# The interpolated MLP weight in eight staged units, and the third K tile's maximum ahead of the scaling of image 1

### Which function is being tuned?

```python
def attention(x):                         # x: (16, 512, 1024), after _ln_c
    q, k, v = split(einsum('dc,bcn->bdn', w_qkv, x))     # 8 heads of 64
    k = softmax(k, axis=-1)               # over the 1024 tokens
    q = softmax(q, axis=-2)               # over the 64 channels of a head
    qv = einsum('bhct,bhdt->bhcd', q, v)
    out = einsum('bhcd,bhdn->bhcn', qv, k)
    return einsum('dc,bcn->bdn', w_proj, out) + b_proj

def ffn(t):                               # t: (16, 1024, 512), after _ln_t
    ll, lh, hl, hh = haar_dwt2(t)         # ll: (16, 512, 256)
    ll_up = interp_linear_last(ll, 512)   # 256 channels to 512
    h = gelu(ll_up @ fc1_w.T + fc1_b, approximate=False)  # 2048 hidden
    ll_new = h @ fc2_w.T + fc2_b
    return haar_idwt2(ll_new, lh, hl, hh)
```

### Which lines change?

The first maximum of image 0's K tile 2 is taken ahead of the scaling of image 1's first half, and no taps stand ahead of it any more. `fc_staged` is loaded in eight units (one tile of rows of one quarter, four rows each, so that rows 2 and 3 are loaded twice) through two buffers. The taps of unit 0 now stand ahead of the first residual of image 0, those of units 1 and 2 beside the other residuals, and those of units 3 to 7 in chunks 1, 3, 5, 6 and 7 of image 1; none are left among image 1's K tiles. The last two splits of `w1` on ACT and the last K low part on POOL move by some places. GpSimd's second channel sum of image 1 moves from chunk 6 to chunk 5, and its sums of image 0's last two quarters wait for the first quarter's low part. In the scale of the projection weights one of four dependent steps is left out (the factor 512 is added to the exponent at the end), and ACT bounds one half of the query weight by a sum of absolute values where DVE took the maximum. The buffers of the reciprocal square root's first guess are halved, with waits for their use (not shown below).

```diff
...
 QUARTERS = 4
 QH = HID // QUARTERS
+UNITS = QUARTERS * MT
 DEPTH = 3
...
+TAP_SLOT = (1, 3, 5, 6, 7)
...
-        fc1_st = sb("fc1_staged", [P, ROWS, QH])
+        fc1_st = sb("fc1_staged", [P, 2, TAPS, QH])
...
-            for n in range(QUARTERS):
-                if n:
-                    sp.wait_ge(tap, n * MT * (TAPS - 1))
-                sp.dma_start(fc1_st[:, :, :], fc1_dram[:, :, n * QH:n * QH + QH]).then_inc(fc1_in, 16)
+            for u in range(UNITS):
+                n, m = divmod(u, MT)
+                if u >= 2:
+                    sp.wait_ge(tap, (u - 1) * (TAPS - 1))
+                sp.dma_start(fc1_st[:, u % 2], fc1_dram[:, 2 * m:2 * m + TAPS, n * QH:n * QH + QH]).then_inc(fc1_in[u % 2], 16)
...
             def first_sum(q):
                 pool.wait_ge(x0_in[q], 16)
+                pool.wait_ge(xlo0, 2)
                 add(pair0[:, q], xb[:, 0, 0:2, first_part(q)], xb[:, 0, 2:4, first_part(q)],
                     ALU.add).then_inc(added0[q], 1)
...
-                if t in (3, 6):
+                if t in (3, 5):
                     pool.wait_ge(x1_in, 16)
-                    channel_pair(n1, xb[:, 1, :, :], t // 3 - 1)
-                    channel_sum(n1, t // 3 - 1)
+                    channel_pair(n1, xb[:, 1, :, :], t // 2 - 1)
+                    channel_sum(n1, t // 2 - 1)
...
-            for j in range(3):
+            for j in range(2):
                 k_low(1, j)
             for q in range(QUARTERS):
+                if q == 2:
+                    k_low(1, 2)
...
+            def query_bound():
+
+                act.wait_ge(wq2_in, 16)
+                nc.scalar.activation(unread[:, rows(0), :], stage[Q_PART][:, rows(1), :], ACT.Abs,
+                                     accum_out=scale(Q_PART, 5)).then_inc(w_half_max, 1)
+
...
-            def first_tap(n):
-                act.wait_ge(fc1_in, 16 * (n + 1))
-                act.wait_ge(small_in, 80)
-                act.wait_ge(n0.var, FIRST)
-                for m in range(MT):
-                    copy(w1[:, m, n * QH:n * QH + QH], fc1_st[:, 2 * m, :], scale=coef[:, m, 0:1]).then_inc(tap0, 1)
+            def first_tap(u):
+                n, m = divmod(u, MT)
+                act.wait_ge(fc1_in[u % 2], 16 * (u // 2) + 16)
+                if u == 0:
+                    act.wait_ge(small_in, 80)
+                    act.wait_ge(n0.var, FIRST)
...
             first_square(0)
+            query_bound()
             first_guess(0)
...
             block_diagonal(0)
-            guess(n1, stat[0], 0, eps_c)
-            first_tap(0)
+            guess(n1, stat[0], 0, eps_c, guess_row, (n0.inv_dev, FIRST))
             k_tile(0, 2)
             k_high(0, 2)
             for p in range(PAIRS):
                 mt_high(0, p)
-            guess(n1, stat[1], 1, eps_c)
+            guess(n1, stat[1], 1, eps_c, guess_row, (n1.inv_dev, 1))
+            first_tap(0)
             k_tile(0, 3)
             k_high(0, 3)
             for h in range(2):
                 act.wait_ge(xs1, h + 1)
                 wait(act, k_full, 0, PAIRS)
                 copy(xn_hi[:, :, half(h)], xc[:, :, half(h)]).then_inc(xhi1, 1)
-            first_tap(1)
+            for u in (1, 2):
+                first_tap(u)
...
-                if t == 3:
-                    first_tap(2)
+                if t in TAP_SLOT:
+                    first_tap(3 + TAP_SLOT.index(t))
                 if t == 6:
-                    guess(t0, stat[0], 0, eps_t)
+                    guess(t0, stat[0], 0, eps_t, guess_row, (n1.inv_dev, 2))
             v_high(1, CHUNKS - 1)
             k_tile(1, 0)
             k_high(1, 0)
-            first_tap(3)
             k_tile(1, 1)
             k_high(1, 1)
             block_diagonal(1)
+            act.wait_ge(tap, UNITS * (TAPS - 1))
             for q in range(2):
                 copy(w1_hi[:, :, q * QH:q * QH + QH], w1[:, :, q * QH:q * QH + QH]).then_inc(w1_hi_r, 1)
             k_tile(1, 2)
             k_high(1, 2)
             for p in range(PAIRS):
                 mt_high(1, p)
-            guess(t0, stat[1], 1, eps_t)
+            guess(t0, stat[1], 1, eps_t, guess_row, (t0.inv_dev, 1))
+            for q in range(2, QUARTERS):
+                copy(w1_hi[:, :, q * QH:q * QH + QH], w1[:, :, q * QH:q * QH + QH]).then_inc(w1_hi_r, 1)
             k_tile(1, 3)
             k_high(1, 3)
-            act.wait_ge(tap, QUARTERS * MT * (TAPS - 1))
-            for q in range(2, QUARTERS):
-                copy(w1_hi[:, :, q * QH:q * QH + QH], w1[:, :, q * QH:q * QH + QH]).then_inc(w1_hi_r, 1)
             ll_high(0)
             act.wait_ge(fc2_in, 16)
             for k in range(2):
                 if i == MLP_GUESS:
                     nc.scalar.preload_act_table_set("natural_log_exp_and_others")
                     for h in range(2):
...
             def query_max():
-                for k in range(2):
-                    dve.wait_ge((w_in[Q_PART], wq2_in)[k], 16)
-                    nc.vector.tensor_reduce(scale(Q_PART, 4 * k + k), stage[Q_PART][:, rows(k), :], AX.XY, ALU.max,
-                                            apply_absolute_value=True).then_inc(w_half_max, 1)
+                dve.wait_ge(w_in[Q_PART], 16)
+                nc.vector.tensor_reduce(scale(Q_PART, 0), stage[Q_PART][:, rows(0), :], AX.XY, ALU.max,
+                                        apply_absolute_value=True).then_inc(w_half_max, 1)
                 dve.wait_ge(w_half_max, 2)
                 tt(scale(Q_PART, 0), scale(Q_PART, 0), scale(Q_PART, 5), ALU.max).then_inc(w_row_max[Q_PART], 1)
...
                 dve.wait_ge(w_row_max[part], 1)
-                nc.vector.tensor_scalar(diag[:, :], ident[:, :], scale(part, 0), None, ALU.mult).then_inc(w_diag, 1)
+                nc.vector.tensor_scalar(diag[:, :], ident[:, :], scale(part, 0), 1e-30, ALU.mult, ALU.add).then_inc(w_diag, 1)
 
             def weight_scale(part):
 
-                n = 3 * part
+                n = 2 * part
                 dve.wait_ge(w_spread, part + 1)
                 nc.vector.reduce_max(scale(part, 1), spread_max[part], AX.X).then_inc(w_bits, 1)
                 dve.wait_ge(w_bits, n + 1)
-                nc.vector.tensor_scalar(scale(part, 2), scale(part, 1), float(C), 1e-30, ALU.mult,
-                                        ALU.max).then_inc(w_bits, 1)
+                nc.vector.tensor_scalar(scale(part, 2).bitcast(I32), scale(part, 1).bitcast(I32), 0x7F800000, None,
+                                        ALU.bitwise_and).then_inc(w_bits, 1)
                 dve.wait_ge(w_bits, n + 2)
-                nc.vector.tensor_scalar(scale(part, 2).bitcast(I32), scale(part, 2).bitcast(I32), 0x7F800000, None,
-                                        ALU.bitwise_and).then_inc(w_bits, 1)
-                dve.wait_ge(w_bits, n + 3)
-                undo = -20 if part == V_PART else -24
+                nc.vector.tensor_scalar(scale(part, 4).bitcast(I32), scale(part, 2).bitcast(I32), -1.0,
+                                        float((268 - C_BITS) * 2 ** 23), ALU.mult, ALU.add).then_inc(w_scaled, 1)
+                undo = (-20 if part == V_PART else -24) + C_BITS
                 nc.vector.tensor_scalar(un_scale(part).bitcast(I32), scale(part, 2).bitcast(I32), 1.0,
-                                        float(undo * 2 ** 23), ALU.mult, ALU.add)
-                nc.vector.tensor_scalar(scale(part, 4).bitcast(I32), scale(part, 2).bitcast(I32), -1.0,
-                                        float(268 * 2 ** 23), ALU.mult, ALU.add).then_inc(w_scaled, 1)
+                                        float(undo * 2 ** 23), ALU.mult, ALU.add).then_inc(w_scaled, 1)
 
             def weight_low(part):
                 col = slice(COLUMN[part], COLUMN[part] + C)
...
-            def gather(n, i):
-
-                dve.wait_ge(fc1_in, 16 * (n + 1))
-                for m in range(MT):
-                    to, by = w1[:, m, n * QH:n * QH + QH], coef[:, m, i:i + 1]
+            def gather(u):
+
+                n, m = divmod(u, MT)
+                dve.wait_ge(fc1_in[u % 2], 16 * (u // 2) + 16)
+                to = w1[:, m, n * QH:n * QH + QH]
+                for i in range(1, TAPS):
                     if i == 1:
-                        dve.wait_ge(tap0, n * MT + m + 1)
+                        dve.wait_ge(tap0, u + 1)
                     else:
-                        dve.wait_ge(tap, (n * (TAPS - 1) + i - 2) * MT + m + 1)
-                    stt(to, fc1_st[:, 2 * m + i, :], by, to, ALU.mult, ALU.add).then_inc(tap, 1)
+                        dve.wait_ge(tap, u * (TAPS - 1) + i - 1)
+                    stt(to, fc1_st[:, u % 2, i, :], coef[:, m, i:i + 1], to, ALU.mult, ALU.add).then_inc(tap, 1)
...
             for j in range(2):
                 k_tile(0, j)
-            newton(n1, stat[0], 0, LN_C_EPS)
+            newton(n1, stat[0], 0, LN_C_EPS, guess_row)
+            k_tile(0, 2)
             x_scale(0)
-            for i in range(1, TAPS):
```

(71 more changed lines are left out.)

### Where does the old version spend its time?

The page is one execution under the profiler, slowest core; times in us unless marked ns, Lnnn a source line. Parts: engine busy times, 40 slices in busy tenths (PEclk is TensorE's granted clock), DMA queues, the critical chain, the costliest instruction groups (busy, mean ns, idle before and its releaser), DMA issues.

```text
span 336.1 us, 3939 instructions; the slowest of 8 cores (328.9 to 336.1 us)
## 1 busy us (share of the span) xinstructions
PE 305.3 (91%) x1484; PEld 198.3 (59%) x1484; DVE 228.1 (68%) x305; ACT 169.6 (50%) x245; POOL 162.9 (48%) x101
## 2 busy tenths in 40 slices
PE   6879999979992999999999984999999999999991
PEld 5734454544541588445455441588888778788870
DVE  0799896985356879368779867769647679632233
ACT  1449766353454470126455353585459869444430
POOL 1060849479941100655778741845904555992000
PEclk9999999997996899999999999899999999999998
DMA  6999200000002400600000510060000000033007
GB/s 153 292 323 320 111 0 2 3 0 0 2 0 47 140 0 2 164 26 2 0 2 0 126 61 2 1 250 2 0 0 0 3 0 0 2 125 125 3 0 250
DMA packets 9171, 21.31 MB, mean 63 GB/s; under 512 B 960, under 2 KB 3136, under 8 KB 8768
## 3 DMA queue, kind: packets, MB, share of 16 engines
q1 hardware_dynamic: 9152, 21.05, 20.0%
HBM read 16.86 MB, written 4.19 MB: 63 GB/s over the span
## 4 chain that ended last, share of the span: by engine, by line
PE 65%; DVE 14%; ACT 6%; DMA 5%; POOL 4%; issue 3%; DVEq 1%; ACTq 0%
PE ring L93 19%; PE ring L95 18%; PE ring L94 18%; DMA fc_staged<-in_fc_rows 3%; DVE w L956 3%; DMA tokens<-in_x 2%; DVE wq_lo L862 2%; PE qv_bank L95 2%; PE qv_bank L93 2%; PE qv_bank L94 2%; POOL xn_lo L456 1%; PE norm_bank L1286 1%; DVE k_max L909 1%; PE norm_bank L93 1%; PE norm_bank L95 1%
## 5 line engine op out<-in xcount | busy, mean ns | idle before, releaser
L93 PE MATMUL ring<-wq_hi,xn_hi 128*128 128x512 f16 x120 | 45.5, 379 | 1.6 <-DVE wq_lo L862 0.8
L95 PE MATMUL ring<-wq_hi,xn_lo 128*128 128x512 f16 x120 | 45.5, 379 | 0.0
L94 PE MATMUL ring<-wq_lo,xn_hi 128*128 128x512 f16 x120 | 45.5, 379 | 0.0
L1017 DVE TENSOR_TENSOR h_lo<-ring,h_hi 128x512 fp32r<-128x512 f32 x32 | 21.8, 689 | 33.3 <-PE qv_bank L95 20.9
L694 ACT ACTIVATE ring<-ring,fc1b 128x512 f32<-128x512 f32 x32 | 21.1, 659 | 33.0 <-PE ring L95 32.9
L93 PE MATMUL ring<-xn_hi,wq_hi 128*128 128x512 f16 x64 | 26.7, 417 | 11.2 <-ACT e_tmp L629 11.2
L437 POOL TENSOR_TENSOR vn_lo<-vn,vn_hi 128x512 f16<-128x512 f32 x16 | 20.6, 1289 | 24.5 <-ACT vn_hi L567 24.3
L644 ACT ACTIVATE ring<-ring,weight_scales 128x512 f32<-128x512 f32 x16 | 10.5, 657 | 43.1 <-DVE ring L925 43.1
L432 POOL TENSOR_TENSOR ek_lo<-e_tmp,ek_hi 128x1024 fp32r<-128x1024 f32 x6 | 14.8, 2460 | 26.1 <-ACT ek_hi L567 26.1
L94 PE MATMUL ring<-xn_lo,wq_hi 128*128 128x512 f16 x64 | 26.4, 412 | 0.0
L95 PE MATMUL ring<-xn_hi,wq_lo 128*128 128x512 f16 x64 | 26.2, 409 | 0.0
(11 more groups left out here) (205 smaller groups left out, 789.0 us busy)
## 6 DMA issues: line engine op xcount, KB each, us to landing
fc_staged<-in_fc_rows SPq DMA_DIRECT2D x4, 1536.0 KB, 11.2
out_dram<-tokens SPq DMA_DIRECT2D x8, 512.0 KB, 3.3
tokens<-in_x SPq DMA_DIRECT2D x4, 512.0 KB, 12.4
tokens<-in_x SPq DMA_DIRECT2D x1, 2048.0 KB, 18.8
w<-in_fc_t SPq DMA_DIRECT2D x1, 2048.0 KB, 8.5
staged<-in_wqkv_t SPq DMA_DIRECT2D x2, 512.0 KB, 9.2
staged_v<-in_wqkv_t SPq DMA_DIRECT2D x1, 1024.0 KB, 11.5
staged<-in_wqkv_t SPq DMA_DIRECT2D x1, 1024.0 KB, 14.9
```

Source lines behind the costliest of these rows:

```text
L93: nc.tensor.matmul(out, a_hi, b_hi, start=start, stop=False, skip_group_check=skip)
L94: nc.tensor.matmul(out, a_hi, b_lo, start=False, stop=False, skip_group_check=skip)
L95: return nc.tensor.matmul(out, a_lo, b_hi, start=False, stop=stop, skip_group_check=skip)
L1017: tt(h_lo[:, i % RING, :], hbank[i % RING], h_hi[:, i % RING, :].bitcast(F32), ALU.subtract).then_inc(h_lo_r.sem, 1)
```

### What were the times without the change?

| What | Before |
|---|---|
| median of 3 runs (lowest to highest) | 336.53 us (335.77 to 336.55) |
| the profiled execution: time; span of its slowest core | 337.91 us; 336.1 us |
| PE busy | 305.3 us (91%) |
| DVE busy | 228.1 us (68%) |
| ACT busy | 169.6 us (50%) |
| GpSimd (POOL) busy | 162.9 us (48%) |
| DVE tap (`w`, line 956), 24 of them | mean 910 ns, shortest 742 ns, longest 2880 ns |
| DVE scaling of half an image (line 894), just ahead of the taps of quarter 0 | 2.29 us |
| load of one quarter of `fc_staged` (1,536 KB) | 11.2 us from issue to landing |

### What was expected?

The prediction took PE to bound the kernel: 10 (pauses) + 3.5 (clock) + 2 (channel sum) + 1 (start) - 1.5 (new waits) = 15 us, so 336.5 - 15 = 321.5 us, between 316.5 and 327.5 us.

### Faster or slower?

The kernel now needs 2.2% less time.

The changed kernel takes 329.19 us (median; 328.52 to 329.39), the kernel before 336.54 us (335.77 to 336.68). The ratio is 0.9778, with a 95% interval of 0.9758 to 0.9798: 2.2% or 7.4 us faster, half of the 15 us that were forecast, and outside the range. Executions in which one die ran at a lower clock and took longer are left out of all times here: two of the four with short taps, and one of the four with ACT's first taps moved.

A forecast was written before the change was run, and what follows sets the result against it.

The forecast's parts named there:

- two pauses: PE's waits of 6.9 and 4.3 us for K tile 2's exponential, images 0 and 1; 10 us expected back.
- The lower clock after a pause: PE ran at a lower clock after each pause, 0.86 around the first; 1.5 to 2 us each, 3.5 us back.
- The start and the sums: 2 us from GpSimd's channel sum a chunk earlier; 1 us from the query weight's low part with GpSimd's sums held back.
- the second pause and its clock: Image 1's wait for K tile 2's exponential: all 4.3 us back, plus 1.5 to 2 us from the clock.
- The step that failed: Image 1's chunks: nine more taps at 0.91 us, 8.2 us, DVE busy 47 of 50 us; 1.5 us of new waits.
- The other side: Image 1's chunks: 15 taps at 2.88 us, DVE needs 77 us, kernel ends near 350 us; chance of slower 0.04.

### Why was the prediction half right?

15 us were forecast and 7.4 us came. The chunks of image 1 are what the forecast had wrong: from their first matmul to the small product with the projection weight behind them PE lost 11.2 us, where 1.5 us had been put down, because DVE's taps were held by GpSimd's additions. With those additions made to wait for the taps, and nothing else changed, PE lost 1.9 us there and the kernel took 320.3 us. Between the two profiled executions the gain of 9.4 us adds up as 6.0 us ahead of the K tiles of image 0, 8.3 us from there to the chunks of image 1, 11.2 us lost in these, and 6.3 us behind them.

- **What makes the kernel faster.** DVE took the maximum of K tile 2, the third of four, late, behind scaling and taps, and PE waited 11.2 us in two pauses for the exponential that needs it. The forecast was 10 us back; the waits fell to 0.6 us, 10.6 us back. The earlier maximum alone does not pay: with it and the later taps of quarter 0, and the weight still staged through one buffer, the kernel took 336.1 us against 337.5 us. PE reached the chunks of image 1 8.4 us earlier and lost most of it there, because the next 1.5 MB could only be loaded behind the moved taps and a residual that PE waited for stood behind that load.
- **The lower clock after a pause.** 3.5 us were forecast for the two. In the stretch from 100 to 125 us the granted clock is 1.00 where it was 0.86. From K tile 0's maximum of image 0 to the first chunk of image 1 the trace gains 8.3 us (a lead of 6.0 us grows to 14.3 us); 6.3 us of that are the wait, and the 2.0 us left are near the forecast for one pause.
- **The start and the sums** were put at 3 us and gave 6.0 us by K tile 0's maximum of image 0 (83.92 to 77.90 us). The low part of the query weight took 2.47 us where it had taken 3.52 us beside GpSimd, as forecast, and the low part of the first tokens 1.28 us for 2.91 us, which was not counted. The wait of 2.5 us for GpSimd's sum in image 0 is gone. That this term came out twice as large as forecast is luck, and it hid 3 us of the miss.
- **Behind the chunks of image 1** PE's lead grows by 6.3 us (from 3.1 to 9.4 us), where the forecast for the second pause and its clock came to about 6 us.
- **The step that failed** is the price of nine more taps (DVE's multiply-adds that build the MLP's first weight, three to a staged unit) in the chunks of image 1: 0.91 us each, the mean of all taps, so 8.2 us more work for DVE, which would then be busy for 47 of 50 us, and 1.5 us of new waits for PE. DVE's busy time there grew by 16.1 us; on DVE the chunks lengthened by 15.3 us, from 49.1 to 64.4 us, and PE lost 11.2 us, 6.6 us of it idle in that stretch, where its granted clock was also 0.95 for 1.00. The mean of 0.91 us had been taken from taps of which most ran alone; in these places four of the five units of three taps took 4.60 us each, and not 2.3 us. The second tap of such a unit starts beside a GpSimd addition, which takes 2.34 us alone, and is held until that has ended: 2.73 us where it takes 0.75 us alone. Two runs show that it is a hold and not work: with the taps of these units cut to 16 of 512 columns, the held one still took 2.28 us and the kernel 322 us; with the full taps and GpSimd's additions made to wait for them, it took 0.76 us, DVE's chunks 55.0 us, and the kernel 320.3 us, 8.9 us less than the change as made.
- **What was left without that hold.** Each unit waits 0.8 to 1.5 us for ACT's first tap (5.3 us in all). Moving those first taps ahead alone brought 1.5 us; with the additions moved as well the kernel took 319.2 us. DVE's chunks were then 53.8 us, 4.6 us over the old 49.1 us, but PE lost only 0.6 us. So without the hold the nine taps cost PE about what the forecast had put down, 1.9 us, or 0.6 us with ACT's first taps moved, for 1.5 us; what it left out was the neighbour that held them.
- **The other side.** The forecast's way to 350 us had all 15 taps at the 2.88 us of the slowest one. That was too much: in four units of five, one tap of three is held through a long addition.

The Trainium skill has the mechanism, in SBUF — State Buffer, section Who interferes with whom: a DVE instruction with two inputs in SBUF contends with a GpSimd instruction that reads SBUF, and the one that starts first keeps the shared port for its whole length. The traces agree: a tap, which reads `fc_staged` and `w`, took 2.73 us for 0.75 us behind an addition, and the addition took 2.80 us for 2.34 us where a tap had started ahead of it. Read beside the slowest tap of before (2.88 us), that section would have told the forecaster to ask of each new place what GpSimd does there.

### What carries over to other kernels?

A mean over instructions of one line may mix two levels, alone and held; before work is moved, look at its shortest and longest instance, and at what the neighbouring engine does at the new place. If GpSimd's work can hold it there, either order the two by a wait, which brought 8.9 us here although GpSimd then stood idle for 2.2 us at each of the five places, or choose another place. What a longer stretch costs is read on the engine that bounds the kernel: 15.3 us more on DVE were 11.2 us on PE, and the last 4.6 us on DVE were 0.6 us on PE. And when an early release is bought by doing other work later, follow the buffers of that work: a load that may only start behind it can bring the wait back.

### What was not expected of the hardware?

A DVE instruction on 16 columns, which takes 0.23 us alone, took 2.28 us when it started beside a GpSimd addition of 2.34 us, and one on 512 columns 2.73 us for 0.75 us. At both sizes that were run, the meeting cost about 2.0 us: what was left of GpSimd's instruction counted, and not the size of DVE's.
